# The first of two mamba scans: B products on TensorE with a scaled identity, short scans from PSUM, C products on VectorE and GpSimd

### What is the reference?

```python
x = x + _L0_attn_a_ref(_layernorm(x), ...)   # LN, again LN with g and b, mamba, LN, 8-expert MoE
...
# D=256, DI=512, NS=16, T=512
xc = _silu(conv_b + sum(conv_w[:, k] * xp[:, k:k+T, :] for k in range(KC)))
proj = xc @ x_proj_w.T                       # dt_r (16 columns), Bm (16), Cm (16)
dt = softplus(dt_r @ dt_proj_w.T + dt_proj_b)
A = -exp(A_log)
def step(h, inp):                            # per channel d (512) and state n (16), over t
    h = exp(dtt[:, :, None] * A) * h + (dtt * xt)[:, :, None] * Bt[:, None, :]
    y = einsum('bdn,bn->bd', h, Ct)
y = (y + xc * D_skip) * _silu(z)
return y @ out_proj_w.T
...
# then FFN, attention over 512 tokens with 16 heads, FFN
```

### What does the change do?

The two norms of x take one set of statistics: both scales are computed on ScalarE from one variance (u_norm applies the product of the two norms, u_keep writes the once-normed x later). This holds for both mambas. In the first block the loop runs over 8 pairs of states times 4 chunks (32 steps): dx is transposed on TensorE once, ScalarE scales an identity by the B values of each token (diag), and TensorE multiplies the two, which leaves dx * B in PSUM for two states and one chunk. VectorE scans it in four instructions of 128x256 (two halves of time for two states). The product with C is on VectorE for chunks 0 and 1 and on GpSimd for chunks 2 and 3; the sum over states is on GpSimd for chunks 0 and 1, and on TensorE (identity matmuls into PSUM) for chunks 2 and 3. ScalarE copies the C rows from PSUM for GpSimd. In the second block the order in which the streams are woven (WEAVE) is changed. The steps p_gate and the wait in hand are told of in the text here: p_gate adds the two partial sums, half of time by half, and gates.

```diff
+def mamba_front():
+
+    return [("x_stats",), ("x_rstd",), ("u_norm",), ("ln_turn",), ("u_keep",), ("in_x", 0), ("in_x", 1), ("conv", 0), ("in_x", 2),
+            ("conv", 1), ("in_x", 3), ("conv", 2), ("gate_mm", 0), ("gate_mm", 1), ("gate_mm", 2), ("conv_silu", 0), ("gate_silu", 0),
+            ("conv", 3), ("gate_silu", 1), ("conv_silu", 1), ("gate_silu", 2), ("gate_mm", 3), ("conv_silu", 2), ("gate_silu", 3),
+            ("conv_silu", 3), ("x_proj",), ("skip",), ("dt_proj",)]
+
+
 def mamba_steps():
 
-    s = [("x_stats",), ("x_rstd",), ("u_stats",), ("u_norm",), ("ln_turn",), ("in_x", 0), ("in_x", 1), ("conv", 0), ("in_x", 2),
-         ("conv", 1), ("in_x", 3), ("conv", 2), ("gate_mm", 0), ("gate_mm", 1), ("gate_mm", 2), ("conv_silu", 0), ("gate_silu", 0),
-         ("conv", 3), ("gate_silu", 1), ("conv_silu", 1), ("gate_silu", 2), ("gate_mm", 3), ("conv_silu", 2), ("gate_silu", 3),
-         ("conv_silu", 3), ("x_proj",), ("skip",), ("dt_proj",), ("dx", 0), ("dx", 1), ("b_row", 0), ("c_row", 0), ("decay", 0), ("decay", 1)]
+    s = mamba_front() + [("bc_parts",), ("dx", 0), ("dx", 1), ("b_row", 0), ("c_row", 0), ("decay", 0), ("decay", 1)]
     for n in range(NS):
         s += [("u", n)]
         s += [("c_row", n)] if n else []
@@ -197,6 +203,24 @@
         s += [("decay", n + 2)] if n + 2 < NS else []
         s += [("weigh", n)]
     return s + [("y_gate",), ("out",), ("hand", 0), ("hand", 1)]
+
+
+def mamba_pair_steps():
+
+    s = mamba_front() + [("b_turn",), ("dx_c", 0), ("dx_c", 1), ("diag", 0), ("p_decay", 0), ("dx_turn", 0), ("dx_c", 2), ("dx_c", 3),
+                         ("u_mm", 0), ("dx_turn", 1), ("u_mm", 1), ("p_decay", 1), ("bc_parts",), ("dx_turn", 2), ("dx_turn", 3),
+                         ("p_decay", 2), ("c_rows", 0)]
+    for i in range(C * NS // 2):
+        m, c = divmod(i, C)
+        s += [("p_scan", i)]
+        s += [("u_mm", i + 1)] if 1 <= i < C * NS // 2 - 1 else []
+        s += [("p_decay", i + 3)] if i + 3 < C * NS // 2 else []
+        s += [("p_weigh", i)]
+        s += [("y_sum", i - 1)] if i % C in (0, 3) and i else []
+        if m + 1 < NS // 2:
+            s += [("diag", m + 1)] if c == 0 else []
+            s += [("c_rows", m + 1)] if c == 2 else []
+    return s + [("y_sum", C * NS // 2 - 1), ("p_gate",), ("out",), ("hand", 0), ("hand", 1)]
 
 
...
+        p_state = state[:].rearrange("p a (b n) t -> p (a b) n t", n=2)
+        p_decay = decay[:].rearrange("p a (b n) t -> p (a b) n t", n=2)
+        dx_t = h1[:, 0].rearrange("p f t -> p (f t)").rearrange("p (j c) -> p j c", j=J)
+        diag = h1[:, 1].rearrange("p f t -> p (f t)").rearrange("p (m j n t) -> p m j n t", m=2, j=J, n=2)
+        c_sb = w_1[:].rearrange("p a k f -> p (a k f)").rearrange("p (m n t) -> p m n t", m=2, n=2)
+        b_t = w_2[:].rearrange("p a f d -> p (a f d)")[:, 0:J * NS].rearrange("p (j n) -> p j n", n=NS)
+
+        def u_bank(i):
+            return pb[:, 2 * (i % 2):2 * (i % 2) + 2]
 
...
-                    def u_stats():
+                    def u_norm():
                         dve.wait_ge(a_rs, 1)
-                        cha.step(layer_apply(dve, ua, xa[:, mamba], a_mv, a_rstd))
-                        layer_stats(cha, dve, ua, a_stats, a_mv, a_var)
-
-                    def u_norm():
+                        layer_apply(dve, va, xa[:, mamba], a_mv, a_both).then_inc(va_ready, 1)
+
+                    def u_keep():
                         dve.wait_ge(a_rs, 2)
-                        layer_apply(dve, va, ua, a_mv, a_rstd).then_inc(va_ready, 1)
+                        layer_apply(dve, ua, xa[:, mamba], a_mv, a_rstd).then_inc(u_kept, 1)
 
...
-                    def x_proj():
+                    def b_turn():
+                        dve.wait_ge(dtr_ready, 1)
+                        dve.tensor_copy(bc_rest[0:NS, :], pa[0:NS, 0]).then_inc(b_taken, 1)
+                        dve.wait_ge(b_turned, 1)
+                        dve.tensor_copy(b_t, pa[:, 1, 0:J * NS].rearrange("p (j n) -> p j n", n=NS)).then_inc(bt_ready, 1)
+
+                    def bc_parts():
 
...
+                    def dx_c(c):
+                        if c == 0:
+
+                            dve.memset(y[:, C:], 0.0).then_inc(odd_zero, 1)
+                        dve.wait_ge(delta_ready, c + 1)
+                        dve.tensor_tensor(dx[:, c], delta[:, c], xc[:, c], ALU.mult).then_inc(dx_ready, 1)
+
+                    def p_scan(i):
+                        m, c = divmod(i, C)
+                        if i == 2:
+
+                            dve.wait_ge(skip_ready, 1)
+                        if m:
+                            dve.wait_ge(y_added if c < 2 else y_summed, 2 * (m - 1) + c % 2 + 1)
+                        dve.wait_ge(u_ready, i + 1)
+                        dve.wait_ge(decay_ready, i + 1)
+                        for hf in range(2):
+                            for n in range(2):
+                                a = slice(hf * T // 2, (hf + 1) * T // 2)
+                                before = p_state[:, c, n, T // 2 - 1:T // 2] if hf else 0.0
+                                if hf:
+                                    dve.wait_ge(half_scanned, 2 * i + n + 1)
+                                dve.tensor_tensor_scan(out=p_state[:, c, n, a], data0=p_decay[:, c, n, a],
+                                                       data1=u_bank(i)[:, hf, n * T // 2:(n + 1) * T // 2], initial=before,
+                                                       op0=ALU.mult, op1=ALU.add).then_inc(scan_done if hf else half_scanned, 1)
+
+                    def p_weigh(i):
+                        m, c = divmod(i, C)
+                        if c < 2:
+                            dve.wait_ge(scan_done, 2 * i + 2)
+                            dve.wait_ge(c_copied, m + 1)
+                            dve.tensor_tensor(p_state[:, c], p_state[:, c], pa[:], ALU.mult).then_inc(weighed, 1)
+
+                    def p_gate():
+
+                        dve.wait_ge(y_added, NS)
+                        dve.wait_ge(y_summed, NS)
+                        for hf in range(2):
+                            a = slice(hf * T // 2, (hf + 1) * T // 2)
+                            cha.inc(dve.tensor_tensor(y[:, 0:2, a], y[:, 0:2, a], y[:, C:, a], ALU.add))
+                            cha.step(dve.tensor_tensor(y[:, 2:C, a], y[:, 2:C, a], pb[:, 4:6, a], ALU.add))
+                            dve.tensor_tensor(y[:, 0:C, a], y[:, 0:C, a], gate[:, :, a], ALU.mult).then_inc(y_gated, 1)
+
...
-                        layer_rstd(cha, act, a_mv, a_rstd[:], eps[:, 0:1], a_rs)
+                        cha.inc(act.activation(a_both[:], a_mv[:, :, 1], ACT.Ln, scale=1.0 + LN_EPS, bias=eps_2[:, 0:1]))
+                        cha.step(act.activation(a_rstd[:], a_mv[:, :, 1], ACT.Ln, bias=eps[:, 0:1]))
+                        act.activation(a_both[:], a_both[:], ACT.Exp, scale=-0.5).then_inc(a_rs, 1)
+                        act.activation(a_rstd[:], a_rstd[:], ACT.Exp, scale=-0.5).then_inc(a_rs, 1)
 
...
+                    def dx_turn(c):
+                        act.wait_ge(dx_turned, c + 1)
+                        act.activation(dx_t[:, :, c * P:(c + 1) * P], pb[:, 4 + c % 2].rearrange("p (j d) -> p j d", j=J),
+                                       ACT.Identity).then_inc(dx_t_ready, 1)
+
+                    def diag_(m):
+
+                        if m == 0:
+                            act.wait_ge(bt_ready, 1)
+                        if m >= 2:
+                            act.wait_ge(u_ready, C * (m - 1))
+                        for j in range(J):
+                            for n in range(2):
+                                last = act.activation(diag[:, m % 2, j, n], ident[:], ACT.Identity, scale=b_t[:, j, 2 * m + n:2 * m + n + 1])
+                        last.then_inc(diag_ready, 1)
+
+                    def p_decay_(i):
+                        m, c = divmod(i, C)
+                        tables.use(LN_EXP)
+                        if i == 0:
+                            act.wait_ge(gate_ready, C)
+                        if m:
+                            act.wait_ge(scan_done, 2 * (i - C + 1))
+                        else:
+                            act.wait_ge(delta_ready, c + 1)
+                        for n in range(2):
+                            last = act.activation(p_decay[:, c, n], delta[:, c], ACT.Exp, scale=neg_a[:, c, 2 * m + n:2 * m + n + 1])
+                        last.then_inc(decay_ready, 1)
+                        if C <= i < C + 3:
+
+                            act.wait_ge(rest_loaded, 10 * 16)
+                            flat = (w_gate, w_up, w_down)[i - C][:].rearrange("p a b -> p (a b)")
+                            act.activation(flat, flat.bitcast(I32), ACT.Copy, scale=1.0 / 127.0).then_inc(ints_scaled, 1)
+
+                    def c_rows(m):
+                        act.wait_ge(c_row_ready, m + 1)
+                        if m >= 2:
+
```

(105 more changed lines are left out.)

### Where does the old version spend its time?

One profiled execution on the slowest core, in us unless ns is written; L12 is line 12 of the kernel. 1 busy time (PEld: TensorE's weight loads), 2 busy tenths in 40 slices (PEclk: granted clock), 3 DMA queues, 4 the chain that ended last, 5 costly groups with the idle time before them and its releaser, 6 DMA issues.

```text
span 1019.7 us, 6145 instructions; the slowest of 8 cores (1007.1 to 1019.7 us)
## 1 busy us (share of the span) xinstructions
PE 628.9 (62%) x2072; PEld 345.5 (34%) x2072; DVE 734.3 (72%) x834; ACT 589.7 (58%) x436; POOL 236.0 (23%) x96
## 2 busy tenths in 40 slices
PE   3711111259999979533799998975245164624877
PEld 1200000244566655322456665542013011101535
DVE  4799999868999998972564674878775756545632
ACT  1742233026855425000479989679999998999101
POOL 0244455202244433310110110212111303030000
PEclk9855555578999979767599999996556567756879
DMA  8000000020122100009222245000900800000000
GB/s 270 5 0 0 0 0 0 1 83 1 62 82 64 41 1 1 0 23 121 83 62 62 84 71 54 0 1 0 144 1 0 83 1 0 0 0 1 21 0 21
DMA packets 18286, 36.75 MB, mean 36 GB/s; under 512 B 2104, under 2 KB 12864, under 8 KB 17872
## 3 DMA queue, kind: packets, MB, share of 16 engines
q1 hardware_dynamic: 18256, 36.38, 16.7%
HBM read 32.17 MB, written 4.19 MB: 36 GB/s over the span
## 4 chain that ended last, share of the span: by engine, by line
PE 26%; ACT 11%; DVE 8%; issue 4%; DMA 2%; POOL 1%; SPq 1%; DVEq 0%; ACTq 0%
PE pb L1192 5%; PE pb L1204 4%; PE pb L1220 4%; PE pb L1237 3%; PE pb L1230 3%; PE pb L1289 2%; ACT score L1029 2%; ACT score L1024 2%; ACT log_m L1008 2%; ACT score L1019 2%; DMA k_stack<-qk_parts 2%; POOL score L1074 1%; PE pa L1278 1%; DVE score L791 1%; DVE n_c L805 1%
## 5 line engine op out<-in xcount | busy, mean ns | idle before, releaser
L1074 POOL TENSOR_TENSOR score<-score,log_m 128x2048 f32<-128x2048 f32 x16 | 73.1, 4570 | 366.8 <-ACT score L1010 366.8
L942 ACT ACTIVATE decay<-delta_dx,neg_a 128x511 f32<-128x511 f32 x128 | 81.6, 709 | 110.9 <-DVE state L594 110.7
L594 DVE TENSOR_TENSOR_SCAN state<-decay,state 128x2048 f32<-128x2048 f32 x32 | 142.1, 4440 | 0.9
L1192 PE MATMUL pb<-mt,w 128*128 128x512 f32 x256 | 119.8, 610 | 0.0
L98 ACT ACT_TABLE_LOAD x57 | 73.1, 1283 | 75.6 <-PEq L402 73.9
L791 DVE TENSOR_SCALAR score<-pa 128x512 f32<-128x512 f32 x128 | 83.7, 683 | 46.0 <-PE pa L1278 34.7
L1204 PE MATMUL pb<-w,h 128*128 128x256 f32 x512 | 114.8, 379 | 0.0
L1061 POOL TENSOR_TENSOR y<-y,state 128x1024 f32<-128x1024 f32 x30 | 70.9, 2365 | 152.9 <-DVE state L594 152.9
L1204 PEld LDWEIGHTS pb<-w,h 128*128 128x128 f32 x512 | 97.3, 190 | 20.1 <-issue 6.4
L1278 PE MATMUL pa<-q_stack,k_stack 128*128 128x512 bf16 x128 | 56.4, 474 | 72.2 <-DVE score L791 29.8
L1289 PE MATMUL pb<-score,v_n 128*32 128x512 f32 x256 | 43.0, 833 | 79.2 <-DVE v_n L818 79.2
(11 more groups left out here) (164 smaller groups left out, 985.8 us busy)
## 6 DMA issues: line engine op xcount, KB each, us to landing
w<-in_w SPq DMA_DIRECT2D x32, 512.0 KB, 3.6
q_stack<-qk_parts SPq DMA_DIRECT2D x32, 128.0 KB, 8.9
k_stack<-qk_parts SPq DMA_DIRECT2D x32, 128.0 KB, 9.7
qk_parts<-w_in_xa SPq DMA_DIRECT2D x1, 1536.0 KB, 5.1
qk_parts<-qk_part SPq DMA_DIRECT2D x1, 1536.0 KB, 5.0
w_in_xa<-in_x SPq DMA_DIRECT2D x2, 512.0 KB, 4.1
w_in_xa<-in_w_in SPq DMA_DIRECT2D x1, 1024.0 KB, 7.7
out<-x_res SPq DMA_DIRECT2D x2, 512.0 KB, 2.9
```

What stands on the lines that cost most here:

```text
L594: dve.tensor_tensor_scan(out=flat, data0=decay[:, n % 2].rearrange("p c t -> p (c t)"), data1=flat, initial=0.0, op0=ALU.mult, op1=ALU.add ...
L942: last = act.activation(decay[:, n % 2, c, 1:], delta[:, c, 1:], ACT.Exp, scale=neg_a[:, c, n:n + 1])
L1074: pool.tensor_tensor(s, s, att["log_m"][:, h % 2], ALU.subtract).then_inc(diff_pool, 1)
L1192: last = pe.matmul(bank, w_1[:, e % 2, k, f * P:(f + 1) * P], mt[:, k], start=k == 0, stop=k == KD - 1)
```

### How fast was the old version?

| | value |
|---|---|
| time, median of 3 | 1021.02 us |
| the profiled execution: its time, its span (slowest core) | 1021.76 us, 1019.7 us |
| spans of the 8 cores | 1007.1 to 1019.7 us |
| busy: VectorE, TensorE, ScalarE, GpSimd | 734.3, 628.9, 589.7, 236.0 us |
| first block: dtr ready for dt_proj | 39.5 us |
| first block: first product with B starts | 46.58 us |
| first block: first gating instruction (L609) starts | 195.10 us |
| first block: last instruction (L621) starts | 208.45 us |
| the exp of one chunk of decay (L942), mean | 709 ns |
| second block: from the first statistics of x (L105) to those of ua | 210.31 to 215.14 us |

### What was predicted before the run?

VectorE was taken to bound the first block: its loop comes to 127 us, 21 to 22 us less; with 3.5 and about 4 us from dropped statistics and 2 from the output product, about 31 us less: 990 us, range 974 to 1009.

### Did it help?

Change in run time: -3.9%.

The kernel takes 981.94 us (median of 4 runs, 979.39 to 986.53) against 1022.08 us for the kernel before (median of 4, 1020.83 to 1024.96): 40 us less, a ratio of 0.961 with a 95% interval of 0.9584 to 0.9636. The chip can fall into a slower state in which a die shows a lower clock; the ratios and totals given here are of runs outside it, and where there were few of them the text reads single stages of the trace instead.

A forecast was written before the change was run, and what follows sets the result against it.

The forecast's parts named there:

- the scan piece: First block's loop, VectorE: a scan piece of 256 takes 0.69 us, about 0.73 with its gap, 93 us for all 128.
- the C products': First block's loop, VectorE: the 16 C products of 1024 left there add 20 us, so VectorE needs about 113 us.
- The terms for waits: First block's loop: waits add 4 us inside it, 6 us at its start and 4 us at its end.
- the single variance: Dropped statistics of the norms: save 3.5 us in the first block and about 4 in the second.
- the output product: First block's output product on TensorE: saves 2 us by starting at a higher clock.
- The term for the second block: Second block: the dropped statistics save about 4 us.
- The rival: First block: TensorE stays at half clock, loop 180 us, kernel about 1045 us; chance of slower by over 0.5%: 0.06.
- the rival's arithmetic: First block's loop: TensorE needs 10.7 us per pair of states at full clock, 21.3 at half, against VectorE's 14.

### Why was the prediction right, and which of its terms were mis-sized?

The cause is shown. VectorE paces the first block, and the change takes the product with B and half of the product with C off it: its work in the loop fell from 144.1 to 103.0 us. With the old loop alone put back into the changed kernel, the first block ended at 207.4 us in place of 174.3, and the whole took 1019.1 us in place of 981.9. Conversely, the C products of two chunks moved from GpSimd back to VectorE (16 x 1.22 = 19.5 us) made the first block 19.8 us longer, 18.2 of them in the loop, though TensorE's granted clock was 0.81 in that trace and 1.00 in the one it is compared with.

- Forecast: faster, 990 us, range 974 to 1009. Measured: 981.94 us. Direction and place were right: about 36 of the 40 us are gained in the first block (its end moved from 210.0 to 174.3 us, medians of the cores). Not every step of the sum was right: the scans were put too high, the waits too low, and the saving in the second block is not there.
- The mis-sized term was the scan piece. The forecast took a fixed 0.16 us per instruction and a gap, 0.73 us per piece of 256 elements, from long instructions that depend on one another, and so 113 us for all of VectorE's work in the loop. Measured, four pieces take 2.43 us (0.61 each), or 2.57 before a C product, because neighbours belong to different states and overlap; 8 pairs of states with TensorE's wait removed take 8 x 12.28 = 98 us. That is 15 us less, 13 of them the scans' (80 us in place of 93), the rest the C products'. With the pieces put in the order of their states, so that every second one depends on its neighbour, a pair takes 13.43 us: 0.14 us more per dependent piece, 9 us in all, of which 2 are hidden in the wait for TensorE that goes with them. A piece then takes 0.70 us on average, still under the 0.73 of the forecast, as every second one still starts early. The Trainium skill, page "VectorE: DVE Perf Modes", section "The DRAIN you can't avoid", says of consecutive instructions that the next does not start until the pipe is empty, and that one which is not held starts earlier. The trace agrees with the second half, 0.09 us before the end of a piece of 0.75 us; these runs varied only whether a piece needs the result of the one before it, so they do not show what else may hold one.
- The terms for waits were a little too small, and hid part of that. From the start of the projection of delta (37.2 us) to the first scan (51.5 us) it took 14.3 us, where before the loop's first product with B came after 7.0 (39.5 to 46.6 us): 7 us more at the loop's start, where the forecast had 6. The first C rows came late (one wait of 4.6 us), and the steady loop waits 0.26 us per pair, together some 7 us where it had 4. The end took 5.6 us where it had 4. In all 7 + 98 + 7 + 6 = 118 us, against the forecast 127 (before: 148.5).
- Two small terms were about right: the single variance was forecast at 3.5 us in the first block and gave 2.6; the output product, forecast 2 us shorter, took 7.9 us in place of 9.8 (medians of the cores).
- The term for the second block was not borne out. About 4 us were forecast there from the single variance. From the first block's end to the end of the span, medians of the cores, the time did fall from 805.7 to 802.3 us, but only 1.5 of that lie in the second block (258.6 to 257.1 us), and the one core of before that had the clock of the kernel after through that block took 257.2 us. The rest lies in the third block, whose instructions are the same. With the old loop and the same later blocks as the kernel after it was 806.4 us. So no run shows these 3.4 us to be the single variance's or the order's, and that they come near the forecast 4 is luck. With the old order put back the kernel took 984.2 to 986.9 us.
- The rival (TensorE stays at half clock and sets the pace, 1045 us) did not come. The granted clock dipped to 0.50 at 60 to 66 us, in the first pairs of states, was 1.00 from 69 us on (core 3) and stayed there with TensorE busy 48.7 of 54 us. Leaving out part of TensorE's sums, 8 us in 54, left the time as it was (981.5 and 984.0 us). But the rival's arithmetic was sound: where the chip granted 0.81, TensorE was busy 53.4 of 54 us in a version with half of VectorE's C product left out, and a pair of states took 13.83 us against the 12.54 of the kernel after. By that figure TensorE needs an estimated 11.2 us per pair at full clock (the forecast had 10.7) and would need 22.4 at half.

### What carries over to other kernels?

- Work moved to another engine pays in full only while that engine stays below the old one at the clock it is granted. Here TensorE needs 11.2 us of a period of 12.54 per pair of states at full clock, and at a granted 0.81 it is over it, with 13.83 us: cost the move at each clock that the traces show, not only at the best.
- Cutting a serial instruction into pieces costs less than the fixed part of a lone instruction suggests, if the pieces next to each other belong to independent chains: here 0.61 us per scan of 256 elements interleaved, 0.14 us more for each one that follows the one it depends on.
- A stage's end, compared over all cores, tells a cause where the total is noisy: the first block ended at 174 us in the kernel after, at 207 with the old loop, and at 194 with the C products back on VectorE, where the totals could not be compared. The granted clock of the stage has to be read beside it: with half of VectorE's C product left out the block ended later, at 189 us, because TensorE was granted 0.81.

### What did the runs show of the hardware that was not expected?

**A third clock.** With the C products of two chunks moved back to VectorE, and with half of VectorE's C product left out, all eight cores were granted 0.81 from 96 to 150 us; with the scan pieces in the order of their states it was the cores of one die. That is neither of the two levels 0.50 and 1.00. The kernel after, with TensorE busy 90% there on all eight cores, had 1.00, and so had, on another chip than these three, the kernel with part of TensorE's sums over the states left out. The Trainium skill, page "TensorE: Matmul & The Clock Gate", section "Seeing it yourself", tells of a peak-current limiter that takes a whole die to 13/16 of the clock, 81.2%, once three of its cores run dense matmuls. The runs agree in the figure and in that it falls on a whole die. They do not bear out that matmuls on three cores are enough: all four cores of both dies ran them at 1.00 in the kernel after. Whether the chip or something else decides is open.

**The same second block, 4 us apart.** The kernel after and the one with the old loop have the same second block. It took 256.9 to 257.3 us on the cores of the first and 261.1 to 261.6 on seven cores of the second; the eighth, core 4, took 256.6. The windows from 24 to 60 us into that block: the kernel after (core 0), then the one with the old loop, core 1 and core 4.

```profile
199.35:235.35 36.00, 35.66 (x104) 18.79 (x103) 31.41 (x27) 30.21 (x42) 10.96 (x6) 0.95 0.10 30
```

```profile
231.71:267.71 36.00, 35.66 (x87) 16.77 (x86) 29.51 (x25) 26.96 (x37) 8.60 (x5) 0.86 0.09 30
...
230.43:266.43 36.00, 35.66 (x105) 18.82 (x104) 31.41 (x27) 30.21 (x41) 10.94 (x6) 0.95 0.10 30
```

TensorE is equally busy in all three, 35.66 of 36 us, but at a granted 0.86 it got through 87 instructions in place of 104. The fast cores were also granted more in the first 24 us of the block, 0.79 in place of 0.72. Other traces fall into the same pattern. With part of TensorE's sums in the first block left out, four cores had 0.91 in the second stretch (the first line below, core 4) and took 258.5 us, four had 0.95 and took 256.9 to 257.2. Before, with its own second block, six cores had 0.91 and took 258.6 to 258.9, and core 6 had 0.95 (the second line) and took 257.2.

```profile
199.71:235.71 36.00, 35.66 (x99) 18.29 (x98) 29.78 (x26) 28.80 (x39) 10.96 (x6) 0.91 0.10 30
...
232.81:268.81 36.00, 35.32 (x99) 17.53 (x98) 32.63 (x31) 29.40 (x40) 10.69 (x6) 0.95 0.10 30
```

So the same block takes some microseconds more or less by its granted clock, with no instruction of it altered; what decides on which side a core falls was not tried.
